# Last four attention steps of a fused embedding, attention and FFN kernel: another order on TensorE, VectorE and GpSimd, two more tiles normalised by VectorE

**Trace summary.** One profiled execution on the slowest core, in us unless ns is written; L12 is line 12 of the kernel. 1 busy time (PEld: TensorE's weight loads), 2 busy tenths in 40 slices (PEclk: granted clock), 3 DMA queues, 4 the chain that ended last, 5 costly groups with the idle time before them and its releaser, 6 DMA issues.

```text
span 147.1 us, 3499 instructions
## 1 busy us (share of the span) xinstructions
PE 122.1 (83%) x1203; PEld 91.2 (62%) x1203; DVE 116.6 (79%) x449; ACT 85.8 (58%) x246; POOL 63.5 (43%) x98
## 2 busy tenths in 40 slices
PE   6899998699999799997999977987997979893200
PEld 6798994244785676674777746876433569693100
DVE  3026989988496998998989677989979988689792
ACT  4002230395464999997899965641699927900371
POOL 5002283310000345999999995406991004920000
PEclk9999999999999999999999999999999999999555
DMA  4799994000000000000000000000000000000057
GB/s 135 268 350 400 265 266 160 2 0 0 0 4 0 2 4 0 7 0 4 2 9 0 4 0 0 7 0 0 0 0 0 0 0 4 0 0 0 0 173 249
DMA packets 4468, 8.52 MB, mean 58 GB/s; under 512 B 507, under 2 KB 2651, under 8 KB 4452
## 3 DMA queue, kind: packets, MB, share of 16 engines
q1 hardware_dynamic: 4308, 7.73, 16.4%
q10 hardware_dynamic: 144, 0.59, 1.2%
HBM read 6.77 MB, written 1.55 MB: 57 GB/s over the span
## 4 chain that ended last, share of the span: by engine, by line
PE 29%; POOL 28%; DVE 26%; ACT 6%; issue 5%; DMA 3%; POOLq 1%; ACTq 1%; DVEq 0%
POOL arena_b L466 8%; PE PS L577 8%; POOL xln L471 7%; POOL arena_h L510 7%; DVE hmaxs L1243 4%; DMA wp_sb<-in_wp 3%; PE PS L669 3%; PE PS L662 3%; PE PS L817 3%; POOL rstd L479 3%; PE PS L657 2%; PE PS L699 2%; DVE ymins L1279 2%; PE PS L726 2%; ACT arena_a L934 2%
## 5 line engine op out<-in xcount | busy, mean ns | idle before, releaser
L466 POOL TENSOR_TENSOR arena_b<-arena_b,rden 128x512 f32<-128x512 f32 x16 | 16.7, 1041 | 23.3 <-DVE rden L1098 23.3
L879 ACT ACTIVATE arena_b<-arena_a,negmax 128x128 f32<-128x128 f32 x64 | 24.9, 395 | 1.2 <-DVE negmax L1086 1.2
L563 PE MATMUL PS<-ones 128*128 128x128 f32 x142 | 20.6, 298 | 1.5 <-POOL spread L424 1.1
L563 PEld LDWEIGHTS PS<-ones 128*128 128x128 f32 x142 | 18.7, 209 | 2.6 <-POOL spread L424 1.1
L1086 DVE CUSTOM_DVE_ANT_0 arena_a<-PS,arena_g 128x128 f32<-128x128 f32 x64 | 14.9, 285 | 2.9 <-PE PS L699 2.0
L577 PE MATMUL PS<-wp_sb,arena_a 128*128 128x192 f32 (+1 forms) x84 | 16.8, 357 | 0.5 <-DMA wp_sb<-in_wp 0.5
L577 PEld LDWEIGHTS PS<-wp_sb,arena_a 128*128 128x128 f32 (+1 forms) x84 | 14.6, 198 | 1.8 <-DMA wp_sb<-in_wp 0.8
L934 ACT ACTIVATE arena_a<-PS,w_sb,gscale 128x512 f32<-128x512 f32 (+3 forms) x15 | 13.9, 1028 | 2.5 <-PE PS L787 2.5
L843 ACT ACTIVATE std<-mv,eps_ln 128x1 f32<-128x1 f32 (+2 forms) x8 | 2.4, 294 | 21.3 <-DVE mv L970 21.3
L1243 DVE TENSOR_REDUCE hmaxs<-arena_a 128x1 f32<-128x1024 f32 (+5 forms) x9 | 13.5, 1549 | 1.3 <-ACT arena_a L934 1.1
L510 POOL TENSOR_SCALAR arena_h<-arena_c,xsc,xs 96x512 f16<-96x512 f32 (+1 forms) x5 | 10.3, 2073 | 6.8 <-DVE xs L1214 6.8
(11 more groups left out here) (210 smaller groups left out, 267.1 us busy)
## 6 DMA issues: line engine op xcount, KB each, us to landing
arena_a<-in_patches SPq DMA_DIRECT2D x6, 384.0 KB, 8.3
out<-arena_c SPq DMA_DIRECT2D x4, 288.0 KB, 2.3
w_sb<-in_w SPq DMA_DIRECT2D x1, 579.0 KB, 17.2
wp_sb<-in_wp ACTq DMA_DIRECT2D x1, 576.0 KB, 5.1
arena_f<-in_w SPq DMA_DIRECT2D x1, 576.0 KB, 12.9
arena_g<-in_w1t SPq DMA_DIRECT2D x1, 576.0 KB, 14.6
hid_sb<-in_hid SPq DMA_DIRECT2D x1, 545.5 KB, 9.4
arena_b<-in_ids SPq DMA_DIRECT2D x1, 385.0 KB, 11.3
```

The lines of the kernel that those rows point to most:

```text
L466: pool.tensor_tensor(prob[:, i % 3, :, :], prob[:, i % 3, :, :], rden[:, i % 2, :].rearrange("p (n a) -> p n a", a=1).to_broadcast([128, 4 ...
L563: pe.matmul(PS[:, bank, 0:128], ones[:, :], ones[:, :], start=True, stop=True)
L879: act.activation(prob[:, i % 3, n, :], biased[:, i % 2, n, :], ACT.Exp, bias=negmax[:, i % 2, n:n + 1], scale=-1.0, accum_out=sums[:, i % ...
```

**Starting point.**

- median of 3 runs: 147.87 us (147.84 to 148.71)
- profiled execution: 148.87 us, its span 147.1 us
- TensorE (matmul) busy: 122.1 us, 83%
- VectorE busy: 116.6 us, 79%
- ScalarE busy: 85.8 us, 58%
- GpSimd busy: 63.5 us, 43%
- mean granted clock of TensorE: 0.962

**Computes.**

```python
h = concatenate([tok(x), txt(x_txt)], axis=1)            # (16, 126, 192)
# attention: 5 x 5 neighbourhood of keys, softmax, weighted values
logits = einsum('nhwd,nhawbd->nhwab', q, kk) + bias
attn = softmax(logits.reshape(nh, H, W, k * k), axis=-1).reshape(nh, H, W, k, k)
out = einsum('nhwab,nhawbd->nhwd', attn, vv)
h = h + attention_block(_layernorm(h))
# feed-forward: needs the extrema of the whole normalised h before it can start
x = _layernorm(h)
global_max_x = abs(x).max(axis=(0, 1))
cs = 2.0 ** round_ln(global_max_x ** 0.5 / max_weight ** 0.5)
xq = fq_act_asym(x / cs)                                   # global min and max again
h = h + ffn(xq, fq_weight(w1 * cs), fq_weight(w2))
```

**Modification.** VectorE takes over the normalisation of tiles 8 and 9 from GpSimd; GpSimd then works out 1/sqrt for tiles 8 and 9 one by one (`deviation`) in place of as a pair. TensorE transposes the probabilities ahead of the normalised rows in step 16, and ahead of weighing the values, too, in step 17. VectorE's steps from 15 on are written out: `denominators(15)` comes after `normalise2(10)` as before but `save_xt` and `extrema` of older tiles stand later, `extrema(7)` and `extrema(9)` after `normalise2(11)`, and `extrema(11)` ahead of `stats2(15)`.

```diff
-SHORT_NORM = QTILES - 6
+SHORT_NORM = QTILES - 8
 NORM_BY_SCALAR = (QTILES - 4, QTILES - 3, QTILES - 2)
 LAST = QTILES - 1
...
-                for stage, lag in ((residual, 4), (score, 0), (project, 4), (weigh_values, 3), (transpose_x, 7), (transpose_p, 2)):
+                stages = ((residual, 4), (score, 0), (project, 4), (weigh_values, 3), (transpose_x, 7), (transpose_p, 2))
+                if step == QTILES:
+                    stages = ((residual, 4), (project, 4), (weigh_values, 3), (transpose_p, 2), (transpose_x, 7))
+                if step == QTILES + 1:
+                    stages = ((residual, 4), (project, 4), (transpose_p, 2), (weigh_values, 3), (transpose_x, 7))
+                for stage, lag in stages:
...
-            for step in range(LAST + 4):
+            for step in range(LAST):
                 for stage, lag in ((bias_and_max, 0), (add_embedding, 4), (denominators, 1), (weight_extras, 1), (stats2, 4), (normalise2, 5), (save_xt, 7), (extrema, 8)):
...
+            bias_and_max(LAST)
+            denominators(LAST - 1)
+            save_xt(LAST - 7)
+            stats2(LAST - 4)
+            normalise2(LAST - 5)
+            denominators(LAST)
+            stats2(LAST - 3)
+            save_xt(LAST - 6)
+            normalise2(LAST - 4)
+            extrema(LAST - 8)
+            extrema(LAST - 6)
+            stats2(LAST - 2)
+            save_xt(LAST - 5)
+            stats2(LAST - 1)
+            save_xt(LAST - 4)
+            extrema(LAST - 4)
             stats2(LAST)
             save_xt(LAST - 3)
             save_xt(LAST - 2)
-            extrema(LAST - 4)
             normalise2(LAST)
             extrema(LAST - 2)
             save_xt(LAST - 1)
```

**Estimate beforehand.** GpSimd's list was taken to bound the last attention steps until about 87.3 us, then a VectorE and TensorE chain. Between 1.3 to 1.5 us with VectorE free and about 0.4 us, it forecast 1.1 us gained: 146.8 us, range 146.0 to 147.8.

**Effect.** The kernel now needs 0.59% less time.

| | before | after |
|---|---|---|
| median, same chip, 13 executions each | 148.71 us | 147.25 us |
| lowest of the 13 | 147.77 us | 147.17 us |
| ratio of time after to before | | 0.9941, 95% interval 0.9916 to 0.9966 |
| span of the profiled execution | 147.1 us | 145.4 us |

The change makes the kernel faster by 0.59% (0.34% to 0.84%), that is by about 0.87 us of 147.87 us. Most executions of each kernel fall in two groups about 0.9 us apart: the median and the profiled execution are of the upper group before (148.71 and 148.87 us) and of the lower one after (147.25 and 147.24 us), and the ratio leaves out one far slower execution of each kernel (151.62 and 151.03 us). Lowest time against lowest time the gain is 0.60 us, which lies inside the interval.

The account below looks back on a forecast made before the run.

Parts of the forecast that it names:

- GpSimd's last division could start about 1.3 us earlier, or only 0.4 us.: End of GpSimd's list: two 1.01 us normalisations go, about 0.7 us of small steps come; waiting for VectorE leaves 0.4 us.
- TensorE's new order takes 0.9 us away: TensorE's last steps: transpose_p(15), at 89.23 us though the division ended at 88.32 us, no longer waits behind transpose_x(10).
- two gains that don't add up for tile 14: Earlier division and TensorE's new order: weigh_values(14) now stands behind the same last division, so their gains don't sum there.
- VectorE's minimum of tiles 10 and 11, extrema(11), moves into idle time if there is some.: VectorE at the end: this 0.68 us minimum moves ahead of the last statistics, into any idle time there.
- The strongest way to the other side: Both normalisations hold VectorE over 1 us each; exponentials 14 and 15 slip, weigh_values(14) comes later; end 0.5 us later, 148.4 us.
- optimistic 1.3 to 1.5 us: Gain at the end of the attention counted if VectorE were free: 1.3 to 1.5 us.
- pessimistic 0.4 us: What is left of the last division's 1.3 us if divisions 14 and 15 wait for VectorE: about 0.4 us.
- the pessimistic mechanism: VectorE's two normalisations run long beside GpSimd, ahead of the next tiles' maxima and denominators, so divisions 14 and 15 may wait.

**Why the forecast gain of 1.1 us was too large.**

**The result in one place.** The attention stretch, from the start of GpSimd's first division to the start of the reduction behind VectorE's last minimum, was 47.11 us and became 46.48 us, 0.63 us shorter; times "into the stretch" are counted from that first division, in one profiled execution each. The cause is that VectorE took two normalisations from GpSimd and at the same time got another order: with the two normalisations alone the stretch was 0.22 us shorter than before, with VectorE's order alone 0.16 us, with both and TensorE's old order 0.86 us. TensorE's new order then takes 0.23 us back (46.25 us without it, 46.48 us with it).

**"GpSimd's last division could start about 1.3 us earlier, or only 0.4 us."** The reason for less than 1.3 us was right. The last division started 0.72 us earlier, 37.13 us into the stretch instead of 37.85 us. VectorE's normalisation of tile 9 started at 81.48 us, just behind a division's start, and lasted 1.09 us, where the last one, with GpSimd idle, took 0.38 us; the scores' maxima of tile 15 and the denominators of tile 14 stood behind it, and division 14 waited 0.64 us for them. With that normalisation moved behind the denominators, it took 0.35 us, division 14 started 0.60 us earlier, the last division 0.25 us earlier, and the stretch was 0.24 us shorter than in the changed kernel. The Trainium skill, page "SBUF — State Buffer", section "Who interferes with whom", says that VectorE's tensor_scalar can enter a mode with two ports, and that whoever issues first, it or GpSimd, gets the shared pair of ports for the whole instruction, while the other waits. The 1.09 us beside a division of 1.04 us agree with that. The forecast took both normalisations to be that long; the one of tile 8 took only 0.56 us. It started 0.04 us behind a GpSimd normalisation of 1.01 us and ended 0.41 us ahead of that one's end, so by the profile's times it was not held for the whole instruction.

**"TensorE's new order takes 0.9 us away."** This is the step that failed. The old order made transpose_p(15) stand behind transpose_x(10), which waited 0.79 us for VectorE, and the forecast let the new order of TensorE remove that wait. But VectorE's new order, which puts save_xt(9) ahead of the normalisation of tile 11, removes it by itself. With TensorE's old order transpose_x(10) then ran at once behind weigh_values(14), with the two normalisations moved to VectorE and without them; with the two normalisations alone it still waited 0.39 us. Nor was the wait worth 0.9 us by itself: with VectorE's order alone transpose_p(15) came 0.79 us earlier and the stretch was 0.16 us shorter. What is left of TensorE's new order is mostly its price. It brings transpose_p(15) forward by 0.30 us, but weigh_values(14) waits behind the last division, 38.81 us into the stretch where it was 37.91 us with the old order, and project(14) comes 0.47 us later. Restoring the old order in step 17 alone gave 46.23 us, so that step carries the whole loss. The forecast named the place (two gains that don't add up for tile 14) but counted it as a smaller gain; it was a loss, with the two normalisations moved (0.23 us, 46.48 against 46.25 us) and without (0.29 us, 47.24 against 46.95 us).

**"VectorE's minimum of tiles 10 and 11, extrema(11), moves into idle time if there is some."** There was none where it stands now: it started 0.04 us behind the end of save_xt(11), and the statistics of tile 15 started right behind it. The statistics of tile 14 started 0.96 us earlier in the stretch (89.54 - 48.78 = 40.76 us, before 91.15 - 49.43 = 41.72 us), but those of tile 15 only 0.24 us earlier (91.15 - 48.78 = 42.37 us, before 92.04 - 49.43 = 42.61 us), as the minimum of 0.69 us now stands ahead of them. The normalisation of tile 15, ahead of which the minimum no longer stands, then came 0.63 us earlier (92.66 - 48.78 = 43.88 us, before 93.94 - 49.43 = 44.51 us), which is the gain of the whole. From the statistics of tile 14 to the end VectorE is nearly without a gap, 5.72 us after and 5.39 us before. Whether extrema(11) is better left behind save_xt(13) was not run, so its own price is open.

**"The strongest way to the other side: the exponentials slip, weigh_values(14) comes later, and the end moves back by 0.5 us."** Both happened in part, and the end still moved forward. ScalarE ended the exponentials of tile 15 at 36.67 us into the stretch, 0.53 us later than before (36.14 us), and weigh_values(14) started at 38.81 us, 0.47 us later than before (38.34 us), the latter by TensorE's new order. Before, the last division started 1.7 us behind the end of these exponentials, as GpSimd was busy with its own list; after, it started 0.5 us behind it.

**The size.** Between an optimistic 1.3 to 1.5 us and a pessimistic 0.4 us the forecast took 1.1 us, nearer the optimistic end; the pessimistic mechanism was the one that ran, softened to 0.72 us at the division and 0.63 us at the end. The 0.47 us that are missing (1.1 us less 0.63 us) are about the sum of two costs: 0.25 us for TensorE's step 17 and 0.24 us for the place of tile 9's normalisation, each measured with a kernel that differs from the changed one in that alone. Whether the two add up is not shown, as no kernel had both. The measured ratio, 0.9941, is 0.87 us; the lowest times differ by 0.60 us, about as the stretches do, and what the ratio shows beyond that is within its own interval. The time, 147.25 us, lies inside the range of 146.0 to 147.8 us.

**What to carry to other kernels.**

When several lists of in-order engines are changed together, find out for each wait which single reorder removes it: a second one aimed at the same wait brings nothing and can bring its own wait, as transposing the last probabilities early did here (0.23 us back out of 0.86 us). Work moved from a busy engine to an idle one is worth what its place in the new list lets through; put it behind whatever feeds the busy engine, above all where it grows long beside that engine's work, as 0.35 us became 1.09 us here. A stretch between two events inside one execution resolves 0.1 us where whole times scatter by 0.9 us.

**What the runs showed of the hardware.**

VectorE's normalisation of 128x192 f32 took 0.38 us with GpSimd idle, and 1.09 us whenever it started 0.06 to 0.07 us behind the start of a GpSimd division of 1.04 us. One that started later in a division was shorter: 0.84 us at 0.31 to 0.32 us behind the division's start, 0.67 us at 0.49 us, 0.42 us at 0.73 to 0.74 us. Each of these ended 0.11 to 0.12 us behind the end of the division, and the division took its 1.04 us in every case; only those that started in the last 0.2 us of a division took no more than 0.38 us. One that started 0.04 us behind the start of a GpSimd normalisation of 1.01 us took 0.56 to 0.57 us, one that started 0.15 us behind it took 0.45 us, and each ended 0.60 to 0.61 us behind that start. So in both cases the GpSimd instruction, which had started first, set the end of VectorE's and was not lengthened itself. Why VectorE is held to the end of a division and only through the first part of a normalisation is open. The first two lines here are of the kernel with the two normalisations alone, the last two of the changed kernel.

```profile
83.99 1.04 POOL L466 TENSOR_TENSOR arena_b<-arena_b,rden 128x512 f32<-128x512 f32 x1 [0.63 <-DVE rden L1098]
84.31 0.84 DVE L1136 TENSOR_SCALAR xln<-arena_f,mv,rstd 128x192 f32<-128x192 f32 x1
```

```profile
78.50 1.01 POOL L471 TENSOR_SCALAR xln<-arena_f,mv,rstd 128x192 f32<-128x192 f32 x1
78.54 0.56 DVE L1141 TENSOR_SCALAR xln<-arena_f,mv,rstd 128x192 f32<-128x192 f32 x1 [0.35 <-POOL rstd L489]
```

The first matmuls of the embedding ran at different rates in the two profiled executions, though the granted clock read 1.00 in both from 5 to 12 us: 24 in 6.07 us before, 12 in 2.39 us and 12 in 2.22 us after.

```profile
5.82 6.07 PE L577 MATMUL PS<-wp_sb,arena_a 128*128 128x192 f32 x24 [0.49 <-DMA wp_sb<-in_wp]
```

```profile
5.76 2.39 PE L577 MATMUL PS<-wp_sb,arena_a 128*128 128x192 f32 x12 [0.44 <-DMA wp_sb<-in_wp]
9.03 2.22 PE L577 MATMUL PS<-wp_sb,arena_a 128*128 128x192 f32 x12 [0.87 <-DMA arena_a<-in_patches]
```

It was the first 12 that were slow. VectorE took the result of the first 12 at 9.98 us before and at 8.19 us after:

```profile
9.98 0.36 DVE L1018 TENSOR_TENSOR htok<-PS,vec_sb 128x192 f32<-128x192 f32 x1 [7.32 <-PE PS L577]
```

```profile
8.19 0.36 DVE L1023 TENSOR_TENSOR htok<-PS,vec_sb 128x192 f32<-128x192 f32 x1 [5.53 <-PE PS L577]
```

From the first matmul on that is 4.16 us against 2.43 us, while the 12 behind them took about 2 us in both. After, TensorE then waited 0.87 us for a DMA and before it did not, so only a part of the difference is left when the text embedding starts, at 11.73 us before and 11.08 us after; this is where the 0.65 us ahead of the stretch come from. The cause is not settled here; the change doesn't touch that part, and the profiled executions of all the other kernels started the stretch at 48.70 to 48.84 us, as the changed kernel did.
